# Binary 3x3 layer and filter layer: the second stage rebuilt on image halves, with an accumulating DMA for two of a chunk's eight tap adds

## The chip, the cores and the metric

The kernel runs on one core of a Trainium2 chip. The metric is device time in microseconds (us) of one execution, lower is better. The names of the engines are those of the profile: PE (TensorE, with PEld for its weight loads), DVE (VectorE), ACT (ScalarE), POOL (GpSimd), SP (SyncE, which here only starts DMAs).

## What is computed

The input x is [32, 64, 112, 112] in float32. Cut to what matters:

```
# layer 0
out = conv3x3(sign(x + b0), scale * sign(w))            # values +-1
x1  = prelu(batchnorm(out) + x + b1, alpha) + b2         # batch statistics over all 32 images
# layer 1
s   = filter_norm(einsum('bchw,tc->bthw', x1, sw) + sb)  # 9 spatial filters per pixel
cf  = filter_norm(relu(mean_hw(x1) @ cw1.T + cb1) @ cw2.T + cb2)   # 9 channel filters per image and channel
acc = sum over 9 taps (i, j):  pad(x1)[i:i+H, j:j+W] * s[tap] * cf[:, tap]
a   = where(acc >= 0, acc, 0.1 * acc)
out = x1 + conv1x9(a, w2) + b2'
```

Batch normalisation needs statistics over all images, so there are two stages with a barrier between them: the first makes the 3x3 sums of all images, keeps them in HBM as float16 and takes their statistics; the second reads x and the sums again and does all the rest.

## The kernel before

**Tiling.** 16 pairs of images; the 128 partitions are (image of the pair, channel). A chunk is 8 rows of a pair, so 128 partitions x 896 pixels; a pair has 14 chunks and the whole has 224. The first stage (L883 and around) is left by the change as it was.

**Second stage, per chunk, ahead of the products** (16 chunks early, `LEAD`): SP loads x into `xin` and the sums into `iin` (L260, L261); DVE adds them with the scale of the normalisation (`add_residual`, L701); ACT makes the negative part (`negated`, L439); DVE finishes the PReLU (`prelu`, L706) into `y`; ACT copies `y` into the padded image `x1` and sums it (`keep_x1`, L444). PE makes the nine spatial filters per pixel, one row of pixels as weights and 18 columns moving (`spatial_rows`, L914, into `pt`); DVE adds the bias (L713), ACT squares (L450), DVE sums (L718), ACT takes the root (L454, L456), DVE inverts (L722), POOL scales (`norm_filter`, L345, into `u`). ACT and DVE split `u` into two float32r parts (L477, L748).

**The products.** PE turns the filters back to pixels in the free dimension (`turn_back`, L925, into `pu`; ACT takes them to `ut`, L481). Then per chunk nine times: PE spreads tap k over the 128 partitions (`spread_tap`, L936, two matmuls into one of two `wide` buffers), DVE multiplies it with the shifted image and the channel filter (`product`, L763) into one of six `prod` buffers.

**The adds.** Eight adds make one sum of nine products: POOL does six (`add_taps`, L368) into two accumulators `z` and `part`, DVE one (`add_last_two`, L772), and an accumulating DMA that POOL starts adds `part` onto `z` (`join_halves`, L374). DVE makes the leaky ReLU (L776).

**The 1x9 convolution.** ACT copies `z` into `xa` and `xb` (L493): the 64 channels of one image twice, the second copy one pixel off, so that two taps fit the 128 rows of PE. Per chunk there are 20 float32 matmuls of 448 columns (`conv1`, L959), each with 64 weight columns; those of the two images run in the two column halves of PE side by side. ACT seeds the accumulator with x1 and the bias (L509; PE opens it with a matmul of zeros, L944) and takes the end result (`finish`, L502); SP stores it (L266).

**Order.** Every engine runs a written-out sequence. A turn is one chunk; within PE's turn the nine taps follow each other and the rest is put between them. PE's tap k waits for the product of tap k-2 (`products`), DVE's product k for PE's tap k (`wide_ready`). The second stage starts with a stretch without products in which 16 chunks are brought ahead, and ends with 16 chunks in which nothing is brought ahead any more. The loops over two chunks are hardware loops (`Fori`).

## Time and profile before

| | |
|---|---|
| runs | 5076.62 us median of three (5070.45 to 5088.79) |
| the profiled execution | 5076.04 us, span of its instructions 5074.3 us |
| PE busy | 4541.9 us (90%) |
| DVE busy | 4378.5 us (86%) |
| POOL busy | 3753.5 us (74%) |
| ACT busy | 2863.1 us (56%) |
| DMA | 102 GB/s over the span, 84 GB/s in the second stage |
| PE's granted clock | 0.97 over the span |

The second stage's first chunk is begun at 715.87 us, the first product starts at 802.7 us, and from there to the end of the span the 224 chunks take 4271.6 us. The prediction goes by this last stretch: it looks at what one chunk costs and at which wait ends last in it.

### The profile page before, as it was taken

The page shows a single profiled execution, that of the slowest core. Times are in us where ns is not written, and L with a number is a line of the kernel's source. Part 1 is how long each engine was busy: PE and PEld are TensorE (multiplying, and loading weights), DVE is VectorE, ACT ScalarE, POOL GpSimd, SP SyncE. Part 2 cuts the span into 40 slices and gives each one's busy share as a digit, 9 for nine tenths or more (in the row PEclk, how much of TensorE's full clock was granted, in tenths as well). Part 3 has the DMA queues.
Part 4 walks back from the last instruction along what each step waited for, and adds up shares of the span by engine and source line. Part 5 has one row for each costly group of instructions (what it writes and reads, how often), then busy time and mean ns, then how long its engine had stood idle before and what let it go on. Part 6 is the DMA issues. An engine that isn't in the chain of part 4 may idle for free.

```text
span 5074.3 us, 90116 instructions
## 1 busy us (share of the span) xinstructions
PE 4541.9 (90%) x24518; PEld 2069.2 (41%) x24518; DVE 4378.5 (86%) x5203; ACT 2863.1 (56%) x4517; POOL 3753.5 (74%) x2053
## 2 busy tenths in 40 slices
PE   5888867999999999999999999999999999999998
PEld 2444445343444343444444343434444434344432
DVE  6888877889888888898888988898888898988896
ACT  5999964555555555555555545555555555555443
POOL 2111115888888888888888878888888887888887
PEclk9999976999999999999999999999999999999999
DMA  8887852333233333332332333333323333323222
GB/s 151 241 243 238 242 174 74 85 89 89 76 89 79 86 89 78 87 89 76 89 89 76 88 79 85 88 79 85 89 76 89 87 80 86 85 79 89 62 54 55
DMA packets 189447, 515.36 MB, mean 102 GB/s; under 512 B 35105, under 2 KB 63777, under 8 KB 189409
## 3 DMA queue, kind: packets, MB, share of 16 engines
q1 hardware_dynamic: 141952, 360.03, 21.0%
q0 software_dynamic: 47456, 154.85, 16.7%
q8 instruction: 20, 0.33, 0.0%
q14 instruction: 19, 0.15, 0.0%
HBM read 257.86 MB, written 154.14 MB: 81 GB/s over the span
## 4 chain that ended last, share of the span: by engine, by line
PE 53%; DVE 15%; issue 11%; DMA 9%; ACT 6%; POOL 2%; DVEq 2%; ACTq 1%; SPq 0%; POOLq 0%
PE acc L959 24%; PE wide L936 16%; DVE prod L763 7%; PE pt L914 6%; DVE xin L701 4%; DMA conv_sums<-iin 4%; DMA z<-part 3%; PE pu L925 3%; ACT x L412 2%; PE wide L883 2%; POOL part L368 2%; PE acc L944 2%; DMA xin<-in_x 1%; PE pt L975 1%; ACT fin L502 1%
## 5 line engine op out<-in xcount | busy, mean ns | idle before, releaser
L763 DVE SCALAR_TENSOR_TENSOR prod<-x,cfn,wide 128x896 f32<-128x896 f32 x2016 | 2258.7, 1142 | 312.0 <-PE wide L936 297.4
L959 PE MATMUL acc<-xa,w2t 128*64 128x448 f32 x4480 | 2146.8, 570 | 3.4 <-ACT acc L509 3.4
L959 PE MATMUL acc<-xb,w2t 128*64 128x448 f32 x4480 | 2146.9, 570 | 0.0
L936 PE MATMUL wide<-ut,sel 128*128 128x448 f32 x4032 | 1351.9, 417 | 156.5 <-DVE prod L763 155.7
L368 POOL TENSOR_TENSOR part<-part,prod 128x896 f32<-128x896 f32 x448 | 1115.5, 2490 | 61.7 <-DVE prod L772 61.7
L936 PEld LDWEIGHTS wide<-ut,sel 128*128 128x128 f32 x4032 | 612.3, 191 | 1287.1 <-issue 650.0
L368 POOL TENSOR_TENSOR z<-z,prod 128x896 f32<-128x896 f32 x448 | 1112.0, 2482 | 0.0
L368 POOL TENSOR_TENSOR part<-prod 128x896 f32<-128x896 f32 x224 | 647.3, 2890 | 444.1 <-DMA z<-part 348.4
L883 PE MATMUL wide<-x,y 128*64 128x448 bf16 x5376 | 555.4, 357 | 138.5 <-DVE x L623 134.7
L959 PEld LDWEIGHTS acc<-xa,w2t 128*64 128x64 f32 x4480 | 452.1, 136 | 472.1 <-issue 443.9
L439 ACT ACTIVATE y<-xin,col 128x896 f32<-128x896 f32 x224 | 233.4, 1042 | 662.0 <-DVE xin L701 661.5
L444 ACT ACTIVATE x<-y,col 128x896 f32 (+1 forms) x224 | 234.0, 1045 | 588.4 <-DVE y L706 588.4
L701 DVE SCALAR_TENSOR_TENSOR xin<-iin,col,xin 128x896 f32<-128x896 f16 x224 | 550.5, 2457 | 4.0 <-DMA iin<-conv_sums 4.0
L914 PEld LDWEIGHTS pt<-swbd,y 128*112 128x112 f32 x3584 | 476.1, 186 | 146.7 <-issue 99.9
L493 ACT ACTIVATE xa<-z 64x896 f32<-64x896 f32 x448 | 427.6, 954 | 164.4 <-DVE z L776 161.5
L368 POOL TENSOR_TENSOR z<-prod 128x896 f32<-128x896 f32 x224 | 505.8, 2258 | 14.5 <-DVE prod L763 14.5
L335 POOL DMA_DIRECT2D conv_sums<-iin x224 | 121.1, 541 | 530.7 <-DVE iin L610 527.2
L914 PE MATMUL pt<-swbd,y 128*112 128x18 f32 x3584 | 482.4, 252 | 25.8 <-DVE tc L713 19.0
L481 ACT ACTIVATE ut<-pu 36x448 fp32r<-36x448 f32 x448 | 237.6, 530 | 469.4 <-PE pu L925 469.4
L412 ACT ACTIVATE x<-xin,par 64x896 f32 (+1 forms) x448 | 468.1, 1045 | 42.4 <-DMA xin<-in_x 29.6
L883 PEld LDWEIGHTS wide<-x,y 128*64 128x64 bf16 x5376 | 289.5, 110 | 403.9 <-DVE x L623 152.6
L959 PEld LDWEIGHTS acc<-xb,w2t 128*64 128x64 f32 x4480 | 452.1, 136 | 0.0
(130 smaller groups left out, 4221.7 us busy)
## 6 DMA issues: line engine op xcount, KB each, us to landing
xin<-in_x SPq DMA_DIRECT2D x448, 224.0 KB, 3.7
xin<-in_x SPq DMA_DIRECT2D x224, 448.0 KB, 4.9
z<-part POOLq DMA_DIRECT2D x224, 448.0 KB, 5.0
out<-fin SPq DMA_DIRECT2D x224, 448.0 KB, 4.6
conv_sums<-iin POOLq DMA_DIRECT2D x224, 224.0 KB, 3.4
iin<-conv_sums SPq DMA_DIRECT2D x224, 224.0 KB, 5.1
fin<-in_L_conv_w SPq DMA_DIRECT2D x2, 144.0 KB, 8.3
z<-in_L_conv_w POOLq DMA_DIRECT2D x2, 144.0 KB, 8.4
```

The lines of the kernel that those rows point to most:

```text
L368: nc.gpsimd.tensor_tensor(dst, a, b, ALU.add).then_inc(added, 1)
L412: nc.scalar.activation(signs[img][lo:hi, ds(m * 2 * ROWS + (s * ROWS + 1), ROWS), 1:W + 1], xin[lo:hi, s], ACT.Sign, bias=par[lo:hi, 0:1]) ...
L439: nc.scalar.activation(y[:, s], xin[:, s], ACT.Relu, bias=cl["nB"], scale=-1.0).then_inc(relu_done, 1)
L444: nc.scalar.activation(x1[:, pair % 2, ds(q * ROWS + 1, ROWS), 1:W + 1], y[:, s], ACT.Identity, bias=cl["shift"], accum_out=gs[:, pair % 2 ...
L481: nc.scalar.activation(ut[0:UROW, s, HR * h:HR * h + HR, :], pu[0:UROW, 0:HR * W].rearrange("p (r w) -> p r w", r=HR), ACT.Copy)\
L493: i = nc.scalar.activation(dst[d[0]:d[1], s, :, at:at + W], z[src[0]:src[1], s], ACT.Copy)
L701: nc.vector.scalar_tensor_tensor(xin[:, s], iin[:, s], cl["A"], xin[:, s], ALU.mult, ALU.add)\
L763: nc.vector.scalar_tensor_tensor(prod[:, (TAPS * s + k) % RING], x1[:, n % 2, ds(m * 2 * ROWS + (s * ROWS + k // K), ROWS), k % K:k % K + ...
L883: i = nc.tensor.matmul(wide[C * img:C * img + C, s, HR * h:HR * h + HR, 0:W], wbin[:, img, k, :], signs[img][:, row:row + HR, column:colum ...
L914: i = nc.tensor.matmul(pt[0:W, SROW * r:SROW * r + SROW], y[:, s, r, :], swbd[:, :], start=True, stop=True)
L936: i = nc.tensor.matmul(wide[:, (TAPS * s + k) % 2, HR * h:HR * h + HR, 0:W], sel[:, k, :], ut[:, s, HR * h:HR * h + HR, :], start=True, st ...
L959: mm = nc.tensor.matmul(acc[C * img:C * img + C, HR * h:HR * h + HR, 0:W], w2t[:, img, p, :], src[:, s, HR * h:HR * h + HR, 2 * p:2 * p + ...
```

## The change

The first stage's work stays. The second stage is written anew:

- **Layout.** The partitions are (upper or lower half of one image, channel). A chunk is 8 rows of each half; an image has 7 chunks (`PER`), the whole still 224 of 128 x 896. Channel filters are thus made per image (32 times) and not per pair; after the last chunk of an image ACT copies one border row each way between the halves (`exchange`).
- **x1.** ACT scales the sums (`scale_sums`); two accumulating DMAs of 64 partitions, started by POOL, add x from HBM (`add_x`); ACT makes the negative part; DVE's `prelu` writes the padded image directly and sums it. `add_residual`, `keep_x1`, the loads of x by SP, and `y` are gone.
- **Filters.** The bias comes from one more matmul of 144 columns (L829), so DVE's bias add is gone; POOL's `norm_filter` goes to DVE and reads `pt`.
- **Adds.** 18 product buffers (two chunks). One accumulating DMA of 128 x 1792 adds products 0 and 1 onto 2 and 3 (`fold_four`); POOL makes the six other adds (`fold_last`, `fold_rest`); `add_last_two` is gone.
- **1x9 convolution.** Even and odd pixels are apart: the 128 rows of PE are (parity of the input pixel, channel), its 128 columns (parity of the output pixel, channel). Per chunk there are 10 float32 matmuls of 448 columns with 128 weight columns. ACT's copies for it are 64 x 448 with a stride of two pixels.
- **Order.** The lead is 9 chunks; the loop of every engine holds 14 turns written out and is passed 14 times.

The core of the diff, cut:

```diff
-            def add_taps(n, m, s, live):
...
-                for i, (dst, a, b, tap, earlier) in enumerate((
-                        (z_, ring[0], ring[1], 1, None), (part_, ring[2], ring[3], 3, None),
-                        (z_, z_, ring[4], 4, 1), (part_, part_, ring[5], 5, 2),
-                        (z_, z_, ring[6], 6, 3), (part_, part_, ring[8], None, 4))):
...
-                pool.dma_start(z[:, s], part[:, :, :], accum_op=ALU.add).then_inc(summed[s], 16)
+            def add_x(n, j):
+
+                until(pool, scaled, n, j, 1, 1)
+                for t, (lo, hi) in enumerate(HALVES):
+                    pool.dma_start(xin[lo:hi, j % 2], rows_of(x, n, j, t), accum_op=ALU.add).then_inc(x_added[j % 2], 16)
+
+            def fold_four(n, j):
+
+                until(pool, products, n, j, TAPS, 4)
...
+                pool.dma_start(prod[:, j % 2, 2:4], prod[:, j % 2, 0:2], accum_op=ALU.add).then_inc(joined[j % 2], 16)
...
+            def fold_last(n, j):
+                p = [prod[:, j % 2, k] for k in range(TAPS)]
+                until(pool, products, n, j, TAPS, 6)
+                add(p[4], p[4], p[5])
+                until(pool, products, n, j, TAPS, 8)
+                add(p[6], p[6], p[7])
+                until(pool, products, n, j, TAPS, 9)
+                until(pool, added, n, j, ADDS, 2)
+                add(p[6], p[6], p[8])
+
+            def fold_rest(n, j):
+                p = [prod[:, j % 2, k] for k in range(TAPS)]
+                until_of_two(pool, joined, n, j, 16)
+                add(p[2], p[2], p[3])
+                until(pool, added, n, j, ADDS, 3)
+                add(p[4], p[4], p[6])
...
+                until(pool, added, n, j, ADDS, 5)
+                add(z[:, j % 2], p[2], p[4])
+
+            def turn(n, j):
+                if there(n, j - 1):
+                    fold_rest(n, j - 1)
+                if there(n, j + LEAD + 1):
+                    add_x(n, j + LEAD + 1)
+                if there(n, j):
+                    fold_four(n, j)
+                    fold_last(n, j)
...
+            def negated(n, j):
+                slot, q = place(j)
+                until_of_two(act, x_added, n, j, 32)
...
-            def add_residual(t, s):
-                dve.wait_ge(in_loaded[s], t * 16 + 32)
-                nc.vector.scalar_tensor_tensor(xin[:, s], iin[:, s], cl["A"], xin[:, s], ALU.mult, ALU.add)\
-                    .then_inc(z0_ready, 1)
...
+            def prelu(n, j):
+                slot, q = place(j)
+                rows = x1[:, slot, q * ROWS + 1:q * ROWS + ROWS + 1, 1:W + 1]
+                until(dve, relu_done, n, j, 1, 1)
+                nc.vector.scalar_tensor_tensor(rows, rows, cl["rise"], xin[:, j % 2], ALU.mult, ALU.add,
+                                               accum_out=gs[:, slot, q:q + 1]).then_inc(x1_ready, 1)
...
-            def add_last_two(n, m, s):
...
+                    if k == 2 and normed:
+                        norm_filter(n, a - 1)
+                    if k == 4 and normed:
+                        low_part(n, a - 1)
+                    if k == 5 and ahead:
+                        prelu(n, a)
...
+                    if k == 7 and there(n, j - 1):
+                        leaky(n, j - 1)
...
+            def spatial_rows(n, j, a, b):
+
+                slot, q = place(j)
+                if a == 0:
+                    until(pe, x1_ready, n, j, 1, 1)
+                    until(pe, lo_done, n, j, 1, 0)
+                    nc.tensor.matmul(pt_rows, ones[:, :], sbwide[0:1, :, :, :].rearrange("p r a k -> p (r a k)"),
+                                     start=True, stop=False)
...
+                i = nc.tensor.matmul(acc[:, half, 0:ROWS * W2], w2t[:, d, :, :].rearrange("p o c -> p (o c)"),
+                                     xq[:, half, j % 2, :, d:d + W2], start=False, stop=d == TILES - 1)
...
+            CONV = {0: ((0, 0), (0, 1)), 1: ((0, 2),), 2: ((0, 3),), 3: ((0, 4),), 4: ((1, 0),), 5: ((1, 1),), 6: ((1, 2),),
+                    7: ((1, 3),), 8: ((1, 4),)}
...
+                    if k == 6 and ahead:
+                        spatial_rows(n, a, 0, HR)
+                    if k == 7 and ahead:
+                        spatial_rows(n, a, HR, ROWS)
```

**The order on DVE** around the PReLU of the chunk that is brought ahead. Before, inside the loop, it stands behind the second product (L706), with L701 and the add L772 ahead of that turn's first product:

```order
L722 RECIPROCAL trs<-tsd 112x16 [waits sd_done]
L772 TENSOR_TENSOR prod<-prod 128x896 [waits products]
L701 SCALAR_TENSOR_TENSOR xin<-iin,col,xin 128x896 [waits in_loaded1]
...
L706 SCALAR_TENSOR_TENSOR y<-y,col,xin 128x896 [waits relu_done]
```

Now it is L695 and stands behind the sixth product, with the split L715 behind the fifth and the leaky ReLU L735 behind the eighth:

```order
L715 TENSOR_TENSOR us<-pt,us 112x8x18 [waits hi_done]
L211 REGISTER_ALU
L211 REGISTER_ALU [waits added]
L729 SCALAR_TENSOR_TENSOR prod<-x,cfn,wide 128x896 [waits wide_ready]
L211 REGISTER_ALU
L695 SCALAR_TENSOR_TENSOR x,gs<-x,col,xin 128x8x112 [waits relu_done]
L211 REGISTER_ALU
L211 REGISTER_ALU [waits added]
L729 SCALAR_TENSOR_TENSOR prod<-x,cfn,wide 128x896 [waits wide_ready]
```

Two instructions of 128 x 896 have gone from DVE's turn, and the PReLU has moved back by four products.

**The order on PE** around the spatial filters of that same chunk. Before (L914), two rows stand behind each of taps 3 to 6, the first with the wait:

```order
L936 MATMUL wide<-ut,sel 128x4x112 [waits products]
L936 MATMUL wide<-ut,sel 128x4x112
L991 REGISTER_ALU
L914 MATMUL pt<-swbd,y 112x18 [waits tc_done,y_ready]
L914 MATMUL pt<-swbd,y 112x18
L959 MATMUL acc<-xa,w2t 64x4x112
L959 MATMUL acc<-xb,w2t 64x4x112
```

Now the bias matmul L829 and four rows (L832) stand behind tap 6 and four rows behind tap 7:

```order
L873 MATMUL acc<-xq,w2t 128x448
L856 MATMUL wide<-ut,sel 128x4x112 [waits products]
L856 MATMUL wide<-ut,sel 128x4x112
L829 MATMUL pt<-sbwide,ones 112x144 [waits lo_done,x1_ready]
L832 MATMUL pt<-swbd,x 112x18 x4
L864 MATMUL acc<-sel 128x448 [waits fin_ready]
L873 MATMUL acc<-xq,w2t 128x448
L856 MATMUL wide<-ut,sel 128x4x112 [waits products]
```

The wait for the PReLU thus stands one tap behind the product after which DVE makes it; before, it stood two taps behind.

**The order on POOL**, one turn of the loop, now:

```order
L349 TENSOR_TENSOR prod<-prod 128x896 [waits joined1]
L211 REGISTER_ALU
L349 TENSOR_TENSOR prod<-prod 128x896 [waits added]
L211 REGISTER_ALU
L211 REGISTER_ALU [waits spread]
L349 TENSOR_TENSOR z<-prod 128x896 [waits added]
...
L340 DMA xin<-in_x 64x896
...
L346 DMA prod<-prod 128x1792 [waits products]
L211 REGISTER_ALU
L349 TENSOR_TENSOR prod<-prod 128x896 [waits products]
L211 REGISTER_ALU
L349 TENSOR_TENSOR prod<-prod 128x896 [waits products]
```

Three adds of the chunk before come first (behind its DMA, `joined`), then the two DMAs for x, the DMA for the products and the first adds of this chunk; before, a turn was six adds, one DMA and L345.

## Rows read from the trace of the kernel before

**Rows 1.** Busy time by engine in one stretch: us, then PE, PEld, DVE, ACT, POOL, clock, DMA share, GB/s.
```profile
2000.00:3000.00 1000.00, 923.26 (x4473) 409.62 (x4471) 878.11 (x942) 529.72 (x898) 843.72 (x419) 0.98 0.32 84
```

**Rows 2.** The chain of work that ended last, whole span, by engine.
```profile
PE 53%; DVE 15%; issue 11%; DMA 9%; ACT 6%; POOL 2%; DVEq 2%; ACTq 1%; SPq 0%; POOLq 0%
```

**Rows 3.** Groups by line and form, 2000 to 3000 us: xcount, busy us, mean ns, idle before.
```profile
L763 DVE SCALAR_TENSOR_TENSOR prod<-x,cfn,wide 128x896 f32<-128x896 f32 x470 | 526.8, 1142 | 75.8 <-PE wide L936 72.5
...
L936 PE MATMUL wide<-ut,sel 128*128 128x448 f32 x942 | 314.3, 415 | 35.6 <-DVE prod L763 35.6
...
L914 PE MATMUL pt<-swbd,y 128*112 128x18 f32 x832 | 107.4, 244 | 0.9 <-DVE y L706 0.9
...
L975 PE MATMUL pt<-h,cw2t 13*128 13x2 f32 x72 | 17.8, 374 | 0.0
```

**Rows 4.** Timeline of PE, about one chunk: start us, duration us, what, idle before.
```profile
2402.42 0.67 PE L936 MATMUL wide<-ut,sel 128*128 128x448 f32 x2
2403.02 0.59 PE L959 MATMUL acc<-xa,w2t 128*64 128x448 f32 x1
...
2406.82 0.36 PE L944 MATMUL acc<-sel 64*128 64x448 bf16 x1 [0.72 <-ACT fin L502]
...
2424.29 0.36 PE L944 MATMUL acc<-sel 64*128 64x448 bf16 x1 [0.60 <-ACT fin L502]
...
2428.25 0.67 PE L936 MATMUL wide<-ut,sel 128*128 128x448 f32 x2 [0.43 <-DVE prod L763]
```

**Rows 5.** Timeline of DVE in the same stretch.
```profile
2403.24 1.15 DVE L763 SCALAR_TENSOR_TENSOR prod<-x,cfn,wide 128x896 f32<-128x896 f32 x1 [0.93 <-PE wide L936]
2404.30 0.29 DVE L718 TENSOR_REDUCE tss<-tsq 112x16 f32<-112x144 f32 x1
...
2410.88 1.15 DVE L706 SCALAR_TENSOR_TENSOR y<-y,col,xin 128x896 f32<-128x896 f32 x1
...
2423.56 2.52 DVE L772 TENSOR_TENSOR prod<-prod 128x896 f32<-128x896 f32 x1
...
2427.06 2.19 DVE L763 SCALAR_TENSOR_TENSOR prod<-x,cfn,wide 128x896 f32<-128x896 f32 x2
```

**Rows 6.** Timeline of POOL in the same stretch.
```profile
2410.99 0.87 POOL L374 DMA_DIRECT2D z<-part  x1 [0.58 <-POOL part L368]
...
2415.95 3.01 POOL L368 TENSOR_TENSOR part<-prod 128x896 f32<-128x896 f32 x1 [1.57 <-DMA z<-part]
2418.93 2.09 POOL L368 TENSOR_TENSOR z<-z,prod 128x896 f32<-128x896 f32 x1
```

**Rows 7.** Timeline of POOL near the end, where nothing is brought ahead.
```profile
4828.35 0.86 POOL L374 DMA_DIRECT2D z<-part  x1 [0.59 <-POOL part L368]
...
4845.29 0.86 POOL L374 DMA_DIRECT2D z<-part  x1 [0.58 <-POOL part L368]
```

**Rows 8.** DMA, 2000 to 3000 us: queues (packets, MB, share of 16 engines), then us to landing.
```profile
q0 software_dynamic: 7488, 23.86, 16.1%
q1 hardware_dynamic: 22464, 59.65, 15.5%
...
z<-part POOLq DMA_DIRECT2D x52, 448.0 KB, 5.0
```

**Rows 9.** The same, 4750 to 5050 us, where no loads run.
```profile
q0 software_dynamic: 2448, 7.80, 14.0%
...
z<-part POOLq DMA_DIRECT2D x18, 448.0 KB, 4.2
```

**Rows 10.** The whole span's DMA queues that carry instructions: packets, MB, share.
```profile
q8 instruction: 20, 0.33, 0.0%
q14 instruction: 19, 0.15, 0.0%
```

**Rows 11.** The products of 650 to 1200 us: durations, first and last start.
```profile
L763 DVE SCALAR_TENSOR_TENSOR prod<-x,cfn,wide x189: 1130/1141/1149, 802.7 to 1196.5; 128x896 f32<-128x896 f32 x189
```

**Rows 12.** Timeline of DVE, first instruction of the second stage's chunks.
```profile
715.87 1.14 DVE L701 SCALAR_TENSOR_TENSOR xin<-iin,col,xin 128x896 f32<-128x896 f16 x1
```

More of the change, by code:

```diff
@@ L220, in chunk_before, with pipeline, there, until @@
-        def chunk_before(t, s):
-            return (t, 0) if s else (t - 2, 1)
+        def pipeline(eng, turn):
+            for j in range(-LEAD - 2, UNROLL):
+                turn(0, j)
+            with eng.Fori(1, ITERS - 1) as n:
+                for j in range(UNROLL):
+                    turn(n, j)
+            for j in range(UNROLL + 3):
+                turn(ITERS - 1, j)
+        def there(n, j):
+            return 0 <= n * UNROLL + j < TOTAL if isinstance(n, int) else True
+        def until(eng, what, n, j, each, more):
+            value = n * (UNROLL * each) + (j * each + more)
+            if not isinstance(value, int) or value > 0:
+                eng.wait_ge(what, value)
@@ L571, in _, with spread_rows @@
-            pipeline(act, begin, ahead, settle, start, turn, drain)
+            def spread_rows(n, j, half):
+                until(act, leaky_done, n, j, 1, 1)
+                if there(n, j - 2):
+                    until(act, conv1_done, n, j - 2, 2, half + 1)
+                for odd, (lo, hi) in enumerate(HALVES):
+                    i = nc.scalar.activation(xq[lo:hi, half, j % 2, :, QPAD:QPAD + W2],
+                                             z[C * half:C * half + C, j % 2, :, odd:W:2], ACT.Copy)
+                i.then_inc(spread, 1)
@@ L573, in _ @@
+            pipeline(act, turn)
         @block.vector
@@ L867, in _ @@
+            pipeline(dve, turn)
         @block.tensor
@@ L1014, in drain @@
[L1014 to L1021 removed]
+                        turn_back(n, j + 1, 1)
+                    if k == 5 and j % PER == PER - 2 and there(n, j + 2):
+                        if nxt:
+                            until(pe, ut_ready, n, j + 1, 2, 2)
+                        hidden(n, (j + 2) // PER)
```

921 lines of the change are left out of this document (375 added, 546 removed).

## The prediction

> **What bounds the kernel now.** Three views, in this order. The busy time by engine in a stretch of the second stage [rows 1] shows PE at 92%, DVE at 88%, POOL at 84% and a granted clock of 0.98, PE's upper level (2.4 GHz): no engine has much room, and no one is full. The chain of waits [rows 2] lays 53% on PE and the rest on all others, so the bound is a lock step in which PE leads. The timelines then give the step itself. In the 1000 us there are 470/9 = 52.2 chunks [rows 3], 19.15 us each; over the whole stretch (5074.3 - 802.7)/224 = 19.07 us [rows 11], since the last 16 chunks, in which nothing is brought ahead, take 17.0 us (4845.29 - 4828.35) [rows 7]. One chunk on PE runs from one opening of the accumulator, 2406.82, to the next, 2424.29; without its wait of 0.60 that is 16.87 us of work [rows 4]. The channel filters add 17.8/52.2 = 0.34 us on the mean [rows 3]. So PE has 17.2 us of work in a chunk of 19.15; the other 1.9 us are waits: for ACT's `finish` in front of the opening (0.72 and 0.60 in two chunks), and for products (35.6/52.2 = 0.68) [rows 3, 4].
>
> POOL's adds have two lengths, 2.09 us and 3.01 us [rows 6]. The long one starts with DVE's leaky ReLU, which also reads two inputs from SBUF; the other way round, DVE's L772 takes 2.52 us when a POOL add is under way, and the PReLU 1.15 us when none is [rows 5]. One such meeting costs about 0.9 us on POOL, or 1 to 2 us on DVE.
>
> **The change, part by part.** All per chunk, for the 215 chunks that run beside a chunk being brought ahead.
>
> *PE.* Spreads, turns, openings and the 8 rows of spatial filters stay in number. The 20 half-width convolution matmuls become 10 of full width with the same 448 columns. Before, the two halves ran together: the convolution of one tap (a pair of matmuls) takes from 2403.02 to the next spread, 0.9 us [rows 4]. No row shows a float32 matmul of 128 weight columns. The lower end is two passes at the 0.3 us of a spread of the same size (two from 2402.42 to 2403.02), 0.6 us; the upper end two passes at the length of a half's own row, 0.59 us, 1.18 us [rows 4]. I take 0.9, as columns and passes are the same: change nothing, with -3.0 and +2.8 us per chunk (ten of them) as ends. The bias matmul is two passes of few columns; the nearest row is the spatial row's 0.244 us [rows 3], so 0.1 to 0.5 us, and I take 0.3. Channel filters: 4 passes per image instead of 20 per pair, 4 x 0.374/7 = 0.2 instead of 0.34 us. Sum: 16.87 + 0.3 + 0.2 = **17.4 us of work**.
>
> *The wait that comes with the new order.* The spatial filters stand behind tap 6 and need the PReLU, which DVE makes behind product 5. From the start of spread 5: 0.82 us until the product starts (2402.42 to 2403.24), 1.06 until DVE's next instruction (2403.24 to 2404.30), 1.15 for the PReLU, 0.1 until PE sees it (2427.06 + 1.06 to 2428.25) [rows 4, 5]: 3.1 us. PE has in that time a spread (0.6), a convolution (0.9) and spread 6 (0.6): 2.1 us. So PE stands 1.0 us in every chunk. The PReLU now also sums its rows; between 0 and 0.2 us for that, I take 0.1. Before, the same wait stood two taps behind, and cost 0.9/52.2 = 0.02 us [rows 3]. With it PE's turn is **18.5 us**. The waits for `finish` and for products go, as both now have a tap or more of slack; if they stay, they are the 1.9 us of above.
>
> *DVE.* Gone: L701, the add L772 and the bias add; new: POOL's scaling. Its turn falls by some 2.2 us of work, from 16.8 (878.11/52.2) [rows 1], and is covered by PE's.
>
> *POOL.* Six adds at 2.09 are 12.5 us, two meetings with DVE (PReLU and leaky ReLU; before, four instructions could meet) 1.8, two waits for its own last add at 0.58 [rows 6] 1.2. DMAs: one at 0.87 [rows 6] for the products and two of 64 partitions, between half of that and all of it, I take 0.6 each, 2.1 in all. That is 17.6 us, below PE's 18.5.
>
> *The accumulating DMA.* What matters is its landing, for the next three adds wait for it. One of 448 KB lands in 4.2 us where no loads run, and its packets took 14.0% of 300 us by 17, 2.47 us of all 16 engines [rows 9]; beside loads 5.0 us, and 16.1% of 1000 us by 52, 3.1 us [rows 8]. Twice the bytes: 4.2 + 2.47 = 6.7 us as the lower end; 5.0 + 3.1 = 8.1 beside loads, and up to 1.9 more because x's own 448 KB (3.1 us) was put into the same queue only 1.2 us ahead: 10.0. If the store and the load of sums (672 of the 1120 KB that took 15.5% of 1000 us by 52, so 1.8 us) [rows 8] come first too, 11.8. I take 9.0, as the loads of x leave SP's queue. The Trainium skill ("DMA: Bandwidth & Descriptors", Anatomy of one DMA) has 2.0 us plus bytes by 436 GB/s, for these 0.92 MB 4.1 us as an estimate; it would give 3.1 us for the old DMA, whose row has 4.2, so accumulating is slower than that rule and I go by the row. POOL's round from one such DMA to the next is its landing, three adds with a wait and a meeting (6.3 + 0.6 + 0.9), and the two issues for x (1.2): 9.0 + 9.0 = 18.0 us, just under PE.
>
> *ACT* goes from 529.72/52.2 = 10.1 us [rows 1] to about 11; hidden.
>
> *Ends.* Bringing ahead before the first product took 87 us (715.87 to 802.7) [rows 11, 12] for 16 chunks. Now it is 11 turns, each with a DMA in its round (some 5 us of landing, two ACT instructions of 1 us and an issue: 7.5 to 8): 85 us. I take no change, between -28 (5.4 us a turn as now) and +30. In the last 9 chunks PE loses the spatial filters and the wait: 15.5 us each. The loops: each is passed 14 times; the kernel before has about a hundred passes and only 39 packets on the queues that fetch instructions [rows 10], so a pass cost next to nothing. I take 1 us a pass, 14 us, with 0 and 70 (a load's 5 us each) as ends.
>
> *Sum.* 802.7 + 215 x 18.5 + 9 x 15.5 + 14 = 4934 us of span; the profiled execution is 1.7 us over its span and within 1 us of the median, so **4936 us**, 2.8% faster.
>
> **The rivals.**
>
> *PE alone (0.10).* The PReLU is early enough, or the wide matmuls are quicker than the pairs: 17.4 us or less, 802.7 + 215 x 17.4 + 140 + 14 = 4698 us. For it: DVE has room. Against: DVE's product 5 can't start before spread 5.
>
> *The landing decides (0.17; slower).* If the products' DMA lands later than 10.1 us after its issue, POOL's round passes 19.1 us and the gain is gone. At 10.6 it is 19.6 us and the time 5170 us. For it: two accumulating transfers in one queue, 1.3 MB a chunk instead of 0.45, and only 8 us of adds to hide the second. Against: fewer plain loads beside it.
>
> *The PReLU meets an add (0.15).* By the sum POOL ends a chunk's last add some 0.5 us before the PReLU. If it is later, DVE waits as L772 does (2.52 instead of 1.05) [rows 5], and PE behind it. It dampens itself, as a longer chunk moves the add forward: about half of 1.5 us, 19.2 us, 5084 us: half a per cent either side of no change.
>
> *The loops refetch (0.05).* The bodies hold 14 turns, 460 to 470 instructions on DVE and ACT in the built program. If each pass waits for code as for a load, 5 us, the time is 56 us more, 4992 us. The Trainium skill ("Runtime: NRT & Kernel Launch", Instruction fetch mechanics) says that a taken branch out of the two 256-instruction pages held must fetch first; no run shown here has a body of that size.
>
> **How the numbers follow.** The forecast has 0.53, the rivals as above. Over 0.5% is what a measurement of this kernel can tell from no change: under 5051 us or over 5102. Faster: 0.53 + 0.10 + 0.05 + 0.07 of the meeting = 0.75. Slower: 0.14 of the landing + 0.03 = 0.17; the rest, 0.08, lies between. The forecast's own range is 18.0 to 18.95 us a chunk, 4827 to 5031 us. The range of 8 in 10 goes from 4790 (half of the first rival) to 5110 (19.3 us a chunk, the meeting and the milder half of the landing).
>
> **What would show it.** PE's row L829 with about 1.1 us of idle time before it in every chunk, ended by DVE's L695; POOL's first add of a turn with little idle time ended by the DMA on `prod`; that DMA's landing near 9 us; chunks 18.5 us apart; convolution rows that take 0.9 us per matmul. Wrong would be: idle time of POOL on that DMA of 1 us and more, L695 longer than 2 us, or a chunk that PE fills without waiting.

## The result, and the profile after

| | before | after |
|---|---|---|
| median of the runs, us | 5081.31 (5070.45 to 5088.79, four runs) | 4914.47 (4907.24 to 4916.06, four runs) |
| ratio to before, with its 95% interval | | 0.967 [0.9648, 0.9693] |
| span of the profiled execution, us | 5074.3 | 4914.3 |
| PE, DVE, POOL, ACT busy | 90%, 86%, 74%, 56% | 87%, 72%, 75%, 65% |

The forecast was 4936 us; the time is 22 us below it. The rows of after that answer to those of before follow, from the same stretch.

Busy time by engine, 2000 to 3000 us (PE, PEld, DVE, ACT, POOL, each with its count of instructions; then the granted clock, the DMA share, GB/s), and the chain of waits by engine; they answer to [rows 1, 2]:

```profile
2000.00:3000.00 1000.00, 893.38 (x3598) 558.49 (x3597) 710.53 (x897) 627.63 (x1138) 859.53 (x487) 0.93 0.55 113
```

```profile
PE 53%; issue 16%; ACT 11%; DVE 10%; DMA 6%; POOL 3%; DVEq 1%; POOLq 0%; ACTq 0%; SPq 0%
```

Groups by line in the same 1000 us (count, busy us, mean ns, idle time before and what ended it), for [rows 3]:

```profile
L349 POOL TENSOR_TENSOR prod<-prod 128x896 f32<-128x896 f32 x271 | 654.0, 2433 | 125.7 <-DVE prod L729 117.8 <-DMA prod<-prod 3.0 <-issue 1.9
L873 PE MATMUL acc<-xq,w2t 128*128 128x448 f32 x1081 | 554.8, 604 | 15.0 <-ACT xq L483 15.0
L729 DVE SCALAR_TENSOR_TENSOR prod<-x,cfn,wide 128x896 f32<-128x896 f32 x486 | 554.4, 1146 | 256.8 <-PE wide L856 246.3
L856 PE MATMUL wide<-ut,sel 128*128 128x448 f32 x973 | 480.4, 577 | 12.4 <-issue 12.4
...
L864 PE MATMUL acc<-sel 64*128 64x448 bf16 x108 | 39.4, 365 | 21.2 <-ACT fin L493 21.2
L829 PE MATMUL pt<-sbwide,ones 1*112 1x144 f32 x108 | 26.7, 326 | 58.1 <-DVE x L695 58.1
```

486 products are 54.0 chunks, so a chunk takes 18.52 us; 18.5 was forecast, and before it was 19.15. PE's idle time is spread over four causes: per chunk 58.1/54 = 1.08 us for the PReLU, 0.39 for `finish` (L864), 0.28 for ACT's copies to `xq` (L873), and 12.4 us in four waits for `issue`, one at each pass of the loop, 3.1 us each or 0.23 per chunk.

PE's timeline over one chunk and the start of the next (start us, duration us, what, idle time before), for [rows 4]:

```profile
2399.37 0.92 PE L856 MATMUL wide<-ut,sel 128*128 128x448 f32 x2
2400.12 0.93 PE L873 MATMUL acc<-xq,w2t 128*128 128x448 f32 x2
2400.53 0.92 PE L856 MATMUL wide<-ut,sel 128*128 128x448 f32 x2
2402.60 0.49 PE L829 MATMUL pt<-sbwide,ones 1*112 1x144 f32 x2 [1.15 <-DVE x L695]
...
2409.24 1.78 PE L873 MATMUL acc<-xq,w2t 128*128 128x448 f32 x4 [0.47 <-ACT xq L483]
...
2411.94 0.36 PE L864 MATMUL acc<-sel 64*128 64x448 bf16 x1 [0.52 <-ACT fin L493]
...
2414.20 0.93 PE L856 MATMUL wide<-ut,sel 128*128 128x448 f32 x2
2414.97 0.92 PE L873 MATMUL acc<-xq,w2t 128*128 128x448 f32 x2
2415.37 0.93 PE L856 MATMUL wide<-ut,sel 128*128 128x448 f32 x2
...
2417.99 0.92 PE L856 MATMUL wide<-ut,sel 128*128 128x448 f32 x2
2420.06 0.49 PE L829 MATMUL pt<-sbwide,ones 1*112 1x144 f32 x2 [1.14 <-DVE x L695]
```

The chunk from spread 6 at 2400.53 to the next at 2417.99 lasts 17.46 us, 2.14 of it waits: 15.3 us of work. A tap with nothing between is 1.17 us (2414.20 to 2415.37); in the kernel before it was 0.6 for the spread and 0.9 for the pair of convolution matmuls [rows 4]. Less the same 0.6, the matmul of full width takes 0.57 us. Only the tap as a whole, 1.17 us against 1.5, is sure: by the starts of its rows the spread takes 0.77 us of it and the convolution 0.40.

17.46 is less than the mean of 18.52, above all because in that chunk PE had its upper level throughout (it has no pass of the loop and no channel filters either). One microsecond at a time around the next wait (the columns of the first view; PE's busy time is the second number, the granted clock the third from the right):

```profile
2419.00:2420.00 1.00, 0.00 (x0) 0.00 (x0) 1.00 (x3) 0.00 (x0) 1.00 (x4) 1.00 0.76 165
2420.00:2421.00 1.00, 0.94 (x8) 0.79 (x8) 1.00 (x3) 0.00 (x0) 1.00 (x2) 1.00 0.85 133
...
2422.00:2423.00 1.00, 1.00 (x4) 0.60 (x3) 0.00 (x0) 0.97 (x2) 0.92 (x1) 0.82 0.96 172
2423.00:2424.00 1.00, 1.00 (x7) 0.93 (x6) 0.59 (x1) 0.14 (x1) 0.00 (x0) 0.50 1.18 233
...
2429.00:2430.00 1.00, 1.00 (x3) 0.65 (x3) 0.59 (x1) 0.95 (x3) 1.00 (x1) 0.76 0.00 0
```

PE stands until 2420.06, works, and from about 2422.6 to 2429.5 it has 0.50, the lower level (1.2 GHz). In slices of 1 us the clock fell so 20 times in these 1000 us (a 21st fall begins at their end), each time within 3 us behind a wait of PE of 0.67 us or more. 139 slices lie under 0.75; at half speed that is some 70 us lost, 1.3 per chunk. In the kernel before, the same count over the same 1000 us gives five falls and 30 slices; four of the five come some 5 us behind a wait of 1.57 us for `finish`.

The DMA view for [rows 8] (us to landing at the end):

```profile
q0 software_dynamic: 16455, 74.61, 40.7%
...
prod<-prod POOLq DMA_DIRECT2D x54, 896.0 KB, 9.3
...
xin<-in_x POOLq DMA_DIRECT2D x108, 224.0 KB, 5.0
```

The landing is 9.3 us against the 9.0 taken, and POOL's wait for it 3.0/54 = 0.06 us per chunk.

### The profile page after: what moved, and what is told of

Same layout as the page of the kernel before. It is cut to its first block, busy times and chain, and to the rows that moved or that the text cites. A ratio compares the mean times of both kernels' runs of the same rounds, so it can differ in the third digit from the quotient of the medians.

```text
span 4914.3 us, 76298 instructions
## 1 busy us (share of the span) xinstructions
PE 4286.4 (87%) x20294; PEld 2627.4 (53%) x20294; DVE 3549.5 (72%) x4927; ACT 3191.0 (65%) x5383; POOL 3695.5 (75%) x2276
## 4 chain that ended last, share of the span: by engine, by line
PE 53%; issue 16%; ACT 11%; DVE 10%; DMA 6%; POOL 3%; DVEq 1%; POOLq 0%; ACTq 0%; SPq 0%
PE acc L873 26%; PE wide L856 12%; PE pt L832 6%; ACT xq L483 5%; DMA conv_sums<-iin 4%; DVE z L735 3%; ACT fin L493 3%; DVE prod L729 3%; PE acc L864 3%; PE wide L801 3%; POOL prod L349 2%; PE pt L829 2%; DVE x L695 2%; PE pu L847 2%; DMA xin<-in_x 2%
## 5 line engine op out<-in xcount | busy, mean ns | idle before, releaser
L349 POOL TENSOR_TENSOR prod<-prod 128x896 f32<-128x896 f32 x1120 | 2695.9, 2428 | 504.2 <-DVE prod L729 474.2
L873 PE MATMUL acc<-xq,w2t 128*128 128x448 f32 x4480 | 2293.6, 603 | 73.3 <-ACT xq L483 73.3
L856 PE MATMUL wide<-ut,sel 128*128 128x448 f32 x4032 | 1988.9, 577 | 38.4 <-issue 36.9
L502 ACT ACTIVATE acc<-x,par 64x448 f32<-64x448 f32 x896 | 603.1, 673 | 724.5 <-PE acc L864 707.8
L873 PEld LDWEIGHTS acc<-xq,w2t 128*128 128x128 f32 x4480 | 805.4, 203 | 339.9 <-issue 282.9
L483 ACT ACTIVATE xq<-z 64x448 f32<-64x448 f32 x896 | 549.9, 614 | 537.6 <-DVE z L735 526.8
L801 PE MATMUL wide<-x,wbin 128*64 128x448 bf16 x5376 | 556.6, 358 | 125.7 <-DVE x L606 119.5
L493 ACT ACTIVATE fin<-acc 64x448 f32<-64x448 f32 x896 | 512.3, 572 | 33.0 <-PE acc L873 17.5
L832 PEld LDWEIGHTS pt<-swbd,x 128*112 128x112 f32 x3584 | 477.3, 205 | 51.1 <-issue 37.0
L832 PE MATMUL pt<-swbd,x 128*112 128x18 f32 x3584 | 476.6, 269 | 0.0
L829 PE MATMUL pt<-sbwide,ones 1*112 1x144 f32 x448 | 114.2, 335 | 278.5 <-DVE x L695 278.5
L695 DVE SCALAR_TENSOR_TENSOR x<-x,col,xin 128x896 f32<-128x896 f32 x224 | 259.0, 1156 | 8.8 <-ACT x L440 8.8
```

The costliest lines, as they stand in the source:

```text
L349: nc.gpsimd.tensor_tensor(dst, a, b, ALU.add).then_inc(added, 1)
L483: i = nc.scalar.activation(xq[lo:hi, half, j % 2, :, QPAD:QPAD + W2], z[C * half:C * half + C, j % 2, :, odd:W:2], ACT.Copy)
L493: nc.scalar.activation(fin[C * half:C * half + C, j % 2, :, odd:W:2], acc[lo:hi, half, 0:ROWS * W2].rearrange("p (r w) -> p r w", r=ROWS), ...
L502: nc.scalar.activation(acc[lo:hi, half, 0:ROWS * W2].rearrange("p (r w) -> p r w", r=ROWS), x1[C * half:C * half + C, slot, q * ROWS + 1:q ...
L695: nc.vector.scalar_tensor_tensor(rows, rows, cl["rise"], xin[:, j % 2], ALU.mult, ALU.add, accum_out=gs[:, slot, q:q + 1]).then_inc(x1_rea ...
L801: i = nc.tensor.matmul(wide[C * img:C * img + C, s, HR * h:HR * h + HR, 0:W], wbin[:, img, k, :], signs[img][:, row:row + HR, column:colum ...
```

## The experiments

The theory after this: PE's wait for the PReLU and the lower clock set the time; the full-width convolution pays for both. The rivals: the time hangs on POOL and the accumulating DMA, or on the loops.

### What the full width is worth (e3)

Each convolution matmul is made as two of 64 weight columns, in PE's two column halves as in the kernel before.

```diff
-                i = nc.tensor.matmul(acc[:, half, 0:ROWS * W2], w2t[:, d, :, :].rearrange("p o c -> p (o c)"),
-                                     xq[:, half, j % 2, :, d:d + W2], start=False, stop=d == TILES - 1)
+                for odd, (lo, hi) in enumerate(HALVES):
+                    i = nc.tensor.matmul(acc[lo:hi, half, 0:ROWS * W2], w2t[:, d, odd, :],
+                                         xq[:, half, j % 2, :, d:d + W2], start=False, stop=d == TILES - 1)
```

> Each convolution matmul of 128 weight columns made as two of 64, for even and odd output pixels, side by side in the two column halves, as before the change; same results. Theory (the full-width form is what took PE's tap from 1.51 to 1.17 us): 0.3 us for each of ten matmuls comes back, the chunk grows by 2 to 3.3 us, 5340 to 5620 us. Rival (PE's work is covered by the waits of the lock step): under 5000 us.

Measured: 5691.85 us, ratio 1.1216 [1.1194, 1.1239]. The stretch by engine, and a plain tap on PE at the upper level:

```profile
2000.00:3000.00 1000.00, 964.90 (x3921) 427.01 (x3917) 596.45 (x751) 531.31 (x953) 742.28 (x409) 0.81 0.45 95
```

```profile
2408.64 0.68 PE L856 MATMUL wide<-ut,sel 128*128 128x448 f32 x2
2409.24 0.97 PE L874 MATMUL acc<-xq,w2t 128*64 128x448 f32 x4
2410.14 0.67 PE L856 MATMUL wide<-ut,sel 128*128 128x448 f32 x2
```

The tap is 1.50 us again, 0.33 more than at full width; ten of them are 3.3 us. The clock falls to 0.81 as well, and the chunk becomes 1000/45.3 = 22.1 us, more than was expected. So PE's gain is one matmul of full width in place of two of half, which the prediction had put at nothing, and without it the change would be 12% slower than the kernel before; how much of the 12% is the clock was not taken apart.

### The loops (e2, e6)

```diff
-            with eng.Fori(1, ITERS - 1) as n:
+            for n in range(1, ITERS - 1):
```

> The 14 passes of the loop written out, so that no engine branches back. Theory (each pass costs PE the 3.1 us that its wait with no releaser shows, 12.4 us in four): 14 x 3.1 = 43 us less, about 4870 us. Rival (fetching code that runs straight on costs as much): 4905 us or more. If the waits on constants also save the register instructions on the queues, the gain is more than 45 us.

Measured: 4901.07 us, ratio 0.9656 [0.964, 0.9672]. The queues that fetch instructions carry 126 packets each instead of 158 and 251, and PE's four waits for `issue` in the stretch are gone. The time is some 13 us lower, with intervals that overlap: PE stands 3.1 us at a pass, 43 us in 14, and most of it doesn't reach the end. That the other engines use that time to get ahead is likely, but not shown.

e6 writes out the passes of e5, an order that is told further down. It was expected 10 to 40 us below e5, by a rival equal to it or slower. Measured: 5139.24 us, ratio 1.0133 [1.0116, 1.015], 73 us below e5. That is 5.2 us a pass, more than PE's wait, where e2 gained about 1. So what a pass costs hangs on the order around it. The leaky ReLU, which waits through a POOL add in this order, is shorter in e6 too (3.13 us on the mean of the stretch, 3.37 in e5); how the passes bring that about is open.

### The products' DMA: its landing, and what stands in its place (e8, e4)

e8 issues it behind POOL's first add.

```diff
                 add(p[4], p[4], p[5])
+                fold_four(n, j)
...
-                    fold_four(n, j)
```

> The changed kernel with the accumulating DMA on the products issued behind POOL's first add instead of ahead of it, 2.1 to 2.6 us later. Theory (its landing of 9.3 us ends 1 to 2 us before POOL needs it): POOL now waits for it 0.3 to 1.5 us per chunk, where it was 0.06; what comes of it in the time is between nothing, if PE keeps the bound, and 0.8 us per chunk: 4914 to 5090 us. Rival (the transfer of x ahead of it in the queue sets its landing): it lands 2 us sooner after its issue, POOL's wait stays under 0.2 us and the time within half a per cent of 4914 us.

Measured: 4904.69 us, ratio 0.9666 [0.965, 0.9682], no difference. The rival was right:

```profile
prod<-prod POOLq DMA_DIRECT2D x54, 896.0 KB, 6.6
```

Issued a good 2 us later it lands 2.7 us sooner after its issue, so at about the same moment, and POOL never waits for it. So 2.7 us of the 9.3 were x's transfers ahead of it in the queue. The last chunks of after, where no x is loaded, bear this out (4750 to 4900 us):

```profile
prod<-prod POOLq DMA_DIRECT2D x9, 896.0 KB, 6.4
```

6.6 is the prediction's lower end (4.2 + 2.47 = 6.7), which was the price of this transfer without others in front.

In e4 POOL makes all eight adds and the DMA is gone.

```diff
-                pool.sem_inc(joining)
-                pool.dma_start(prod[:, j % 2, 2:4], prod[:, j % 2, 0:2], accum_op=ALU.add).then_inc(joined[j % 2], 16)
+                p = [prod[:, j % 2, k] for k in range(TAPS)]
+                nc.gpsimd.tensor_tensor(p[2], p[2], p[0], ALU.add).then_inc(added, 1)
+                nc.gpsimd.tensor_tensor(p[3], p[3], p[1], ALU.add).then_inc(added, 1)
```

> The two adds of the accumulating DMA made by POOL, so it makes eight. Theory (POOL has only its 2.2 us a chunk of idle time and the DMA's issue of 1.4 to give): two adds at 2.1 to 3.0 us raise its turn from some 16.5 us of work to 20 us, 5150 to 5350 us. Rival (POOL has room): under 4960 us.

Measured: 6915.55 us, ratio 1.3628 [1.3601, 1.3655], far outside what any theory had. DVE's and POOL's timelines show why:

```profile
2411.59 8.00 DVE L696 SCALAR_TENSOR_TENSOR x<-x,col,xin 128x896 f32<-128x896 f32 x1
```

```profile
2411.94 2.64 POOL L346 TENSOR_TENSOR prod<-prod 128x896 f32<-128x896 f32 x1
2413.97 2.63 POOL L347 TENSOR_TENSOR prod<-prod 128x896 f32<-128x896 f32 x1
2416.00 2.62 POOL L350 TENSOR_TENSOR prod<-prod 128x896 f32<-128x896 f32 x1
```

The PReLU reads two inputs from SBUF and takes 8.00 us (7.5 on the mean) instead of 1.15. It ends 1.0 us, nearly its own length, after the *third* of three adds that follow each other without a gap or a wait. A meeting here does not cost the rest of one add, as the prediction had priced it, but the rest of the whole series. The Trainium skill (SBUF — State Buffer, Who interferes with whom) says that such a DVE instruction contends with GpSimd's reads for a port pair that the two share, that the pair is an exclusive lock, and that the order of issue decides who blocks. The blocking agrees; by that rule the PReLU would have come in behind the first add, at 2414.6 (by the records, which are rough for POOL, it even starts 0.35 us ahead of it), and the row has its end at 2419.6.

Not every series holds DVE to its end. In the kernel before, L701, which also reads two inputs from SBUF, came in between two adds, as the rule of the Trainium skill has it:

```profile
2442.82 2.97 DVE L701 SCALAR_TENSOR_TENSOR xin<-iin,col,xin 128x896 f32<-128x896 f16 x1
```

```profile
2441.90 2.95 POOL L368 TENSOR_TENSOR z<-z,prod 128x896 f32<-128x896 f32 x1
2444.80 2.95 POOL L368 TENSOR_TENSOR part<-part,prod 128x896 f32<-128x896 f32 x1
```

It ends at 2445.79, 0.94 us after the first of them and in the middle of the next, which is 2.95 us long instead of 2.1. The adds differ: each of these two waits for an earlier add of POOL (`earlier` in the diff), and the second row starts within 0.1 us of the first one's end; the three of e4 have no such wait, and their rows overlap by 0.6 us. Wherever DVE waits through more than one add in e1 and e4, the rows overlap by about 0.13 us or more (at 0.13, in e1, both happen); with less, in the kernel before and in e9, it comes in behind the first add but for two cases. That the wait on an earlier add makes the difference is thus likely; no run changed it alone.

### PE's wait for the PReLU, and where it goes (e1, e5, e9)

e1 puts the spatial rows one tap later.

```diff
-                    if k == 6 and ahead:
+                    if k == 7 and ahead:
                         spatial_rows(n, a, 0, HR)
-                    if k == 7 and ahead:
+                    if k == 8 and ahead:
                         spatial_rows(n, a, HR, ROWS)
```

> The spatial filters of the chunk brought ahead stand behind taps 7 and 8 instead of 6 and 7, nothing else. Theory (PE's turn is its work plus the wait for the PReLU): the idle time before the bias matmul falls from 1.08 us a chunk to under 0.2, and 215 chunks give back some 1.0 us each: 4690 to 4720 us against 4914. Rival 1 (POOL's turn is right behind): the chunk stops at POOL's sum of 17.6 us, about 4720 us, and POOL no longer waits for products. Rival 2 (the wait moves to ACT's copies and to its finish, which already hold PE for 0.28 and 0.39 us a chunk): less than 0.3 us a chunk, 4850 us or more. The lower clock, 0.93 over the second stage, stays in the first two as it is; if it comes from the waits it rises, and the time falls by up to 1 us a chunk more.

Measured: 4823.52 us, ratio 0.9509 [0.9493, 0.9525], 91 us below after where the wait alone was worth more than twice that. Groups by line, 2000 to 3000 us, then DVE's and POOL's timelines:

```profile
L873 PE MATMUL acc<-xq,w2t 128*128 128x448 f32 x1113 | 559.6, 593 | 75.9 <-ACT xq L483 75.9
...
L735 DVE SCALAR_TENSOR_TENSOR z<-z 128x896 f32<-128x896 f32 x55 | 161.1, 2928 | 0.0
...
L829 PE MATMUL pt<-sbwide,ones 1*112 1x144 f32 x110 | 27.2, 327 | 0.5 <-DVE x L695 0.5
```

```profile
2427.84 4.65 DVE L735 SCALAR_TENSOR_TENSOR z<-z 128x896 f32<-128x896 f32 x1
```

```profile
2426.47 5.07 POOL L349 TENSOR_TENSOR prod<-prod 128x896 f32<-128x896 f32 x2
```

The wait for the PReLU is gone (0.5 us in 55 chunks). But product 7 is no longer late, so POOL makes its first two adds without a gap, and the leaky ReLU, which used to start at the end of that gap and took 1.08 us, waits through both: 4.65 us, again until 1.0 us after their end. ACT's copies wait for it and PE for them, 75.9/55 = 1.4 us per chunk. One wait was exchanged for another, as the second rival had it: PE's idle time is 2.1 us a chunk here (117.4 in 1000 us) and was 2.0 in after. The gain comes from the clock, which is 0.96 in this stretch; by the same count of slices it costs 0.64 us a chunk instead of 1.3.

e5 keeps e1's order and moves the leaky ReLU to where POOL issues its DMAs and should have no add under way.

```diff
                     if k == 5 and ahead:
                         prelu(n, a)
+                    if k == 5 and there(n, j - 1):
+                        leaky(n, j - 1)
...
-                    if k == 7 and there(n, j - 1):
-                        leaky(n, j - 1)
```

> The spatial rows stand behind taps 7 and 8 as in e1, and DVE makes the leaky ReLU directly behind the PReLU, where POOL issues its DMAs and has no add under way, no longer behind product 7. Theory (in e1 the leaky ReLU of 2.93 us on the mean, 4.65 in the chunk looked at, waits through POOL's back-to-back adds, and ACT's copies and PE wait behind it, 1.4 us per chunk): L735 falls to 1.1 to 1.3 us, PE's wait for xq goes, a chunk takes 16.6 to 17.2 us, in all 4510 to 4640 us. Rival, the clock gives it back: the wait goes, but the chunk stays near 17.6 us, 4710 to 4760 us, at a granted clock of 0.93 or less. Rival, POOL's own sum decides: with six adds of 2.1 to 2.6 us and 3.3 us of DMA issues POOL has no idle time and the chunk is 17.5 us, about 4720 us.

Measured: 5212.3 us, ratio 1.0277 [1.026, 1.0295]: slower than the kernel before. The theory and both rivals were wrong, because the leaky ReLU missed the gap between POOL's adds:

```profile
2422.14 3.37 DVE L735 SCALAR_TENSOR_TENSOR z<-z 128x896 f32<-128x896 f32 x1
```

```profile
2421.64 2.92 POOL L349 TENSOR_TENSOR prod<-prod 128x896 f32<-128x896 f32 x1
```

POOL's add starts 0.5 us sooner, the leaky ReLU stands through it, and as it now sits ahead of product 6, PE waits for products (81.0 us in 1000) at a granted clock of 0.85. Two things could keep the kernel slow: this add, or POOL's wait for ACT's scaling (74 us in 1000). One wait more tells them apart, in e9: POOL's first add waits for the leaky ReLU.

```diff
+                if there(n, j - 1):
+                    until(pool, leaky_done, n, j - 1, 1, 1)
                 add(p[4], p[4], p[5])
```

> e5 with one wait more on POOL: its first add of a turn waits until the leaky ReLU is done. Theory (e5 is slow because POOL's first add starts 0.5 us before the leaky ReLU and DVE then stands through all of it, so that product 6 and PE behind it come late): L735 falls from 3.37 us to 1.1, PE's wait for products (81 us in 1000) to under 20, and the chunk from 20.0 us to 17 to 18; 4550 to 4770 us. Rival (e5 is slow because POOL waits for ACT's scaling, 74 us in 1000, and so begins its turn late): the leaky ReLU gets short, but POOL only loses another 1 us a chunk; 5100 to 5400 us.

Measured: 4746.53 us, ratio 0.9349 [0.9331, 0.9367]. Adding a wait made e5 466 us faster.

```profile
L349 POOL TENSOR_TENSOR prod<-prod 128x896 f32<-128x896 f32 x282 | 623.3, 2343 | 122.9 <-DMA prod<-prod 114.6 <-DVE z L737 3.8
...
L858 PE MATMUL wide<-ut,sel 128*128 128x448 f32 x1009 | 480.7, 559 | 54.8 <-DVE prod L731 43.1 <-issue 11.8
...
L737 DVE SCALAR_TENSOR_TENSOR z<-z 128x896 f32<-128x896 f32 x56 | 60.9, 1087 | 53.4 <-POOL z L349 53.4
```

The leaky ReLU takes 1.09 us, PE's wait for products is halved (43.1, where under 20 was expected), the chunk is 17.8 us as the theory said, and POOL's wait for ACT's scaling, the rival's cause, fell to 8.7 us. Of the 2.1 us that a chunk gained on e5, PE's waits are only 0.5; by the count of slices the other 1.5 are the clock, which went from 0.85 to 0.91. But now POOL waits 114.6/56 = 2.0 us a chunk for the products' DMA, the price that the prediction's rival of the landing named and that after did not pay.

### The clock (e7)

The order of after is kept; in front of the wait for the PReLU stand four matmuls whose result is overwritten.

```diff
-                    until(pe, x1_ready, n, j, 1, 1)
                     until(pe, lo_done, n, j, 1, 0)
+                    for f in range(4):
+                        nc.tensor.matmul(pt_rows, w2t[:, f, :, :].rearrange("p o c -> p (o c)")[:, 0:W],
+                                         w2t[:, 0:3, :, :].rearrange("p d o c -> p (d o c)")[:, 0:ROWS * SROW], start=True, stop=True)
+                    until(pe, x1_ready, n, j, 1, 1)
```

> The changed kernel with four matmuls of 128 rows by 144 columns, whose result is overwritten, in front of PE's wait for the PReLU, about 1.0 us of work in a wait of 1.08 us. Theory (the granted clock falls to 0.93 because PE stands idle in every chunk): the clock in the stretch 2000 to 3000 returns to 0.97 or 0.98, the chunk takes 17.5 us, 4690 to 4750 us. Rival (the clock falls for another reason, or this engine's activity of that size is no matter): the clock stays at 0.93 and the time within half a per cent of 4914 us, or up to 70 us longer where the four matmuls take longer than the wait.

Measured: 4791.87 us, ratio 0.9454 [0.9438, 0.947].

```profile
2000.00:3000.00 1000.00, 920.48 (x4195) 597.37 (x4194) 737.50 (x934) 651.52 (x1180) 892.44 (x509) 1.00 0.57 117
```

Work that nobody needs, put into a wait, takes some 2.5% off the time (2.2% by the two ratios). The granted clock is 1.00 and in slices of 1 us no fall is seen in these 1000 us. So the fall of the clock in after does come from PE standing there. e3 agrees: PE waits 0.67 to 0.87 us for the PReLU in each of its chunks, and all but one of these waits are followed by a fall, some 45 in 1000 us. The gain is 0.77 us per chunk (18.52 to 17.75), not the 1.0 expected: the 1.3 us of the clock come back, and PE's waits for `finish` and `xq` stay and grow a little, 35.9 and 24.7 us in 56 chunks. Not every wait is followed by a fall: e7 has four waits of about 3 us for `issue` and 16 of 1.0 to 1.2 us for `finish` in the same stretch, and in after the one at 2402.60 cost nothing. What else decides it, the runs leave open. The Trainium skill (TensorE: Matmul & The Clock Gate, HAM oscillation) describes a pattern like this one with waits of 3 to 5 us for DMA: PE stands between stretches of matmuls and falls to the lower level each time. That the standing brings the falls agrees, by 0.93 against 1.00 in e7; the lengths do not, as waits of 1.15 us were followed by falls in after and four of 3 us in e7 were not.

### The parts together (e10 to e12)

e10 is e7 with the leaky ReLU behind the PReLU and POOL's wait for it, as in e9; the spatial rows stay behind taps 6 and 7.

> e7 (matmuls in PE's wait) with the leaky ReLU directly behind the PReLU and POOL's first add waiting for it. In e7 PE still waits 0.47 us for xq and 0.51 us for finish in a chunk, since the leaky ReLU comes 4.2 us later than its input allows. Theory: both waits go, L735 stays at 1.1 us, the granted clock at 0.98 to 1.00, the chunk falls from 17.75 to 16.5 to 17.0 us: 4510 to 4630 us. Rival (POOL decides: its six adds, issues and the added wait sum to 17.4 us or more): the chunk stays at 17.4 to 17.8 us, 4710 to 4800 us, with idle time of PE for what follows POOL's adds. Rival (it locks in the bad phase as e5 does): over 5000 us.

Measured: 4720.65 us, ratio 0.9335 [0.9289, 0.9381], inside the range of the first rival, in which POOL decides. PE's waits for `xq` and `finish` are gone, but POOL's cycle is longer and its last add meets the PReLU (1.64 us on the mean), for which PE waits again, with the clock at 0.95. e11 is e10 with the passes written out:

> e10 with the 14 passes written out. In e7 PE waits 3.1 us for issue at a pass, 43 us in all. Theory (with little slack left in the other engines, this comes off the time): 20 to 45 us below e10. Rival (as in e2 the lock step takes it up): 0 to 15 us below e10.

Measured: 4713.53 us, ratio 0.9321 [0.9275, 0.9368]; the intervals overlap, so no gain is shown, as in e2 and as its rival had it. In both POOL waits for the products' DMA (42.0 and 47.9 us in 1000). e12 is e11 with that DMA issued ahead of x's two:

```diff
+                if there(n, j):
+                    fold_four(n, j)
                 if there(n, j + LEAD + 1):
                     add_x(n, j + LEAD + 1)
                 if there(n, j):
-                    fold_four(n, j)
                     fold_last(n, j)
```

> e11 with the accumulating DMA on the products issued ahead of the two on x, not behind them. In e11 POOL waits 47.9 us in 1000 (0.8 us a chunk) for the products' DMA, the PReLU takes 1.6 us since POOL's last add is late, and PE waits 0.8 us a chunk for it. Theory (the 9.5 us of landing hold some 3 us of x's transfer, which stands first in the queue; e8 spoke for it): the products land in 6.5 to 7.5 us, POOL's wait for them goes, the PReLU falls to 1.15 us, PE's wait to under 0.3 us a chunk; 4570 to 4680 us; x lands 2 to 4 us later than 4.4 us, which nobody waits for. Rival (POOL waits for products instead, 61.5 us now, and the phase only shifts; or the clock takes it back): 4690 to 4740 us. Rival (x now comes late, and ACT's negation, the PReLU and PE wait for it): over 4760 us.

Measured: **4441.37 us**, ratio 0.8756 [0.8744, 0.8768], the fastest of all, below what was expected. The stretch by engine, three groups, and the landings:

```profile
2000.00:3000.00 1000.00, 986.75 (x4589) 657.40 (x4589) 809.85 (x1020) 713.92 (x1291) 926.98 (x554) 1.00 0.65 128
```

```profile
L349 POOL TENSOR_TENSOR prod<-prod 128x896 f32<-128x896 f32 x306 | 658.3, 2171 | 63.7 <-DVE prod L732 53.2 <-DVE z L738 1.3 <-POOL prod L349 0.4
...
L698 DVE SCALAR_TENSOR_TENSOR x<-x,col,xin 128x896 f32<-128x896 f32 x62 | 71.5, 1154 | 0.0
...
L835 PE MATMUL pt<-sbwide,ones 1*112 1x144 f32 x124 | 30.6, 326 | 11.2 <-DVE x L698 11.2
```

```profile
prod<-prod POOLq DMA_DIRECT2D x62, 896.0 KB, 7.7
xin<-in_x POOLq DMA_DIRECT2D x124, 224.0 KB, 8.7
```

The products land in 7.7 us (9.5 in e11), x in 8.7 (4.4 in e11), for which only ACT waits a little. POOL's wait for the DMA is gone, the PReLU meets no add (1.15 us), PE waits 11.2/61.4 = 0.2 us a chunk, and with hardly a wait left the clock is 1.00: the chunk falls from 17.4 to 1000/61.4 = 16.3 us. The expectation had no term for the clock, which was 0.96 in e11; 0.04 of 1000 us by 57.4 chunks is 0.7 us. PE is busy 98.7% of the stretch, and 1.14 us of each chunk are the four idle matmuls; a version that does without them and keeps the clock was not tried.

## Why the prediction was right

The forecast of the chunk, 18.5 us, came out at 18.52, but as a sum of errors that cancel. The wait that it put at the centre is there; that the sum meets the time to 22 us is luck.

- **PE's work, 17.4 us: wrong in size.** It is 15.3. The term that failed is the full-width convolution taken at 0.9 us "as columns and passes are the same: change nothing"; it is 0.57 beside a spread of 0.6, about the lower end, which was two passes at the pace of the spread, and e3 shows the 0.33 us per tap by undoing it. Of the signs that the prediction named, 0.9 us per convolution matmul is the one that is missing. Ten of them take off 3.3 us; the other terms together are 1.2 us more than summed (the bias matmul is 0.42 us, 2402.60 to 2403.02, not 0.3; the rest was not taken apart).
- **The new wait, 1.0 to 1.1 us: right in place and cause, its size again by two errors.** 1.08 us on the mean in front of L829, ended by L695, which takes 1.16 us and 0.08 for its sum. DVE's side is as summed: from spread 5 (2399.37) to 2402.60 it is 3.23 us against 3.2. PE's side is 2.08 us against 2.1, but the tap in it is 1.16 instead of 1.5, and spread 6 takes the 0.92 us of its row, as nothing follows it, instead of 0.6.
- **"The waits for `finish` and for products go": half right.** Those for products went; that for `finish` stays at 0.39 and one for `xq` came, 0.28 us. Both are behind the leaky ReLU, which runs long after its input is there; in e10, where it runs right behind the PReLU, both are gone.
- **The clock: not in the sum.** [Rows 1] had 0.98, and nothing was put down for a change. It fell to 0.93, about 1.3 us a chunk. With it the pieces close: 15.3 + 1.08 + 0.39 + 0.28 + 0.23 + 1.3 = 18.6 us. The price of the new wait was thus not 1.08 us but more than twice that.
- **The landing, 9.0 us: right** (9.3), with its bounds: 6.6 alone (e8). The estimate of 4.1 us by the Trainium skill (DMA: Bandwidth & Descriptors, Anatomy of one DMA) was rightly set aside: even with nothing of x ahead of it this accumulating transfer took 6.6.
- **POOL, 17.6 us: near.** Its adds are (654.0 + 113.8)/54 = 14.2 us where 14.3 were summed with two meetings; the three issues are 3.1 us and not 2.1, the waits for its own add are gone. PE's turn covers it.
- **DVE** fell from 16.8 to 710.53/54 = 13.2 us, more than the 2.2 summed: L701 and L772, which are gone, had taken 2.49 and 1.30 us on the mean with the adds that they met; **ACT** rose to 11.6, 11 was said. PE's turn covers both.
- **The loops, 14 us: right in effect** (some 13 in e2), by another way: each pass costs PE 3.1 us, most of which doesn't reach the end in this order. The rival's 5 us a pass was near the wait and far from the time; in e5's order the passes did cost that (e6). The rule of the Trainium skill cited there (Runtime: NRT & Kernel Launch, Instruction fetch mechanics) agrees with the waits at each pass, which are gone in e2, and the 409 packets against 252.
- **The ends.** The first product starts at 786.4 us, 16 earlier than taken (bounds -28 and +30); of the last chunks one takes 14.7 us, not 15.5. Together they are 16 + 9 x 0.8 = 23 us, about the 22 that the forecast is off.

Of the rivals, none gave the time of the changed kernel. The condition of "PE alone" was met in part, as the wide matmuls are quicker than the pairs, but the wait stayed, and the clock took back 1.3 us; the time that it gave was 4698 us. The PReLU met no add: POOL's last add ends at 2400.84, 0.55 us before it starts, and the prediction had 0.5.

```profile
2401.39 1.15 DVE L695 SCALAR_TENSOR_TENSOR x<-x,col,xin 128x896 f32<-128x896 f32 x1
```

```profile
2398.73 2.11 POOL L349 TENSOR_TENSOR z<-prod 128x896 f32<-128x896 f32 x1
```

Two rivals showed up in the experiments. The landing costs POOL 2.0 us a chunk in e9. A two-input DVE instruction, there the leaky ReLU, meets an add in e5, at a ratio of 1.0277. The prediction's price of a meeting, 1.5 us and half of that on the chunk, was too low: in e5 it is 3.37 - 1.08 = 2.3 us behind one add, in e1 up to 3.6 behind two.

## What to carry to other kernels

Price a wait of PE with the clock it may cost: here 1.08 us of waiting cost 1.3 us more, and useless matmuls in the wait paid for themselves. Where DVE instructions with two SBUF inputs and POOL adds share a kernel, give each such instruction a gap in POOL's order by an added wait (e9) and do not let POOL close it by becoming quicker (e1). Put first into a queue the transfer that is waited for: swapping two lines of issues brought 5.8% (e11 to e12) once the rest was in place, while moving the same DMA had brought nothing (e8) when it was not.
